# Attention B: GpSimd squares blocks of 3584 columns behind each pair's signs, with one block of 2048 at the end

## The diff under test

The length of the first eight blocks goes from 3072 to 3584 columns (`T` is 2048). They cover 28672 of the 30720 columns that GpSimd squares, in place of 24576, and one block of 2048 is left behind them in place of one of 4096 and one of 2048. A head has 9 blocks in place of 10. The wait of each block for signs is as before. The number of blocks that a pair's root waits for (`squares_of`) follows from the lengths: 2, 3, 4, 6, 7, 8, 9, 10 before and 2, 3, 4, 5, 6, 7, 8, 9 after.

```diff
@@ -1583,7 +1583,7 @@
             n_runs, n_bank_parts = len(runs), len(bank_parts)
-            beside_clips, pair_cols = 3 * T // 2, 2 * T
+            beside_clips, pair_cols = 7 * T // 4, 2 * T
             early = [(k * beside_clips, (k + 1) * beside_clips) for k in range(PAIRS)]
             by_pool = (NT - 1) * T
             squares = early + [(c, min(c + pair_cols, by_pool)) for c in range(PAIRS * beside_clips, by_pool, pair_cols)]
```

## The computation

```python
x = x + attn_a(layernorm(x)); x = x + ffn(layernorm(x))
x = x + attn_b(layernorm(x)); x = x + ffn(layernorm(x))

def attn_b(x, w_qkv, b_qkv, w_out, b_out):
    q, k, v = split(x @ w_qkv.T + b_qkv)            # to heads; q and k to unit length
    cos = einsum('bhsd,bhtd->bhst', q, k)
    g_dist = arccos(clip(cos, -1 + 1e-7, 1 - 1e-7))
    attn_score = (1.0 + g_dist) ** -3.2
    n_r, n_c = attn_score.sum(-1), attn_score.sum(-2)
    k_tilde = attn_score / n_r[..., :, None] / n_c[..., None, :]
    probs = k_tilde / maximum(k_tilde.sum(-1, keepdims=True), 1e-12)
    return (einsum('bhst,bhtd->bhsd', probs, v) -> (b, s, 256)) @ w_out.T + b_out
```

## The kernel as it stood

| | |
|---|---|
| timed runs before | 2917.84 and 2986.4 us (median 2952.12) |
| profiled execution, its own time | 2913.73 us |
| its span (slowest core; all 2903.7 to 2912.0) | 2912.0 us |
| VectorE (DVE) busy | 2567.0 us, 88% |
| ScalarE (ACT) busy | 2370.4 us, 81% |
| TensorE (PE) busy | 2141.1 us, 74% |
| GpSimd (POOL) busy | 941.4 us, 32% |
| squares on GpSimd (L1837), 150 blocks | 794.8 us |
| signs (L1756), 128 | 336.2 us |
| from one head's first block to the next head's (1679.71 to 1804.51) | 124.80 us |

### Profiler output for the unedited kernel

One profiled execution on the slowest core, in us unless ns is written; L12 is line 12 of the kernel. 1 busy time (PEld: TensorE's weight loads), 2 busy tenths in 40 slices (PEclk: granted clock), 3 DMA queues, 4 the chain that ended last, 5 costly groups with the idle time before them and its releaser, 6 DMA issues. The chain is left out here.

```text
span 2912.0 us, 29489 instructions; the slowest of 8 cores (2903.7 to 2912.0 us)
## 1 busy us (share of the span) xinstructions
PE 2141.1 (74%) x10276; PEld 753.4 (26%) x10276; DVE 2567.0 (88%) x3526; ACT 2370.4 (81%) x2074; POOL 941.4 (32%) x560
## 2 busy tenths in 40 slices
PE   5999998799666766767676676766767676676746
PEld 3222222454312221222222222221222222222213
DVE  3888888568599999999999999999999999999933
ACT  1377776412288999999999999999999999999991
POOL 1122223101101533526244271533526244271500
PEclk8699999899868987888888888887888888888887
DMA  2000000101100000000000000000000000000001
GB/s 86 18 18 15 18 15 10 46 1 42 57 12 11 1 11 11 1 11 1 11 11 1 11 1 11 1 11 11 1 11 1 11 11 1 11 1 0 1 1 42
DMA packets 28375, 39.67 MB, mean 14 GB/s; under 512 B 5893, under 2 KB 23237, under 8 KB 28229
## 3 DMA queue, kind: packets, MB, share of 16 engines
q1 hardware_dynamic: 28085, 37.69, 4.6%
q10 hardware_dynamic: 144, 0.10, 0.0%
HBM read 27.62 MB, written 9.96 MB: 13 GB/s over the span
## 5 line engine op out<-in xcount | busy, mean ns | idle before, releaser
L1837 POOL TENSOR_TENSOR ab_f<-ab_f 128x3072 f32<-128x3072 f32 (+2 forms) x150 | 794.8, 5307 | 1148.1 <-DVE ab_neg L1756 1148.1
L1750 DVE TENSOR_SCALAR ab_f<-ab_psC 128x1024 f32<-128x1024 f32 (+1 forms) x614 | 597.7, 1034 | 34.3 <-PE ab_psC L1668 19.1
L1766 DVE TENSOR_TENSOR ab_f<-ab_psC,ab_f 128x1024 f32<-128x1024 f32 (+1 forms) x615 | 590.4, 1035 | 4.6 <-PE ab_psC L1672 3.0
L1697 PE MATMUL ab_psX<-ab_f,ab_per_right 128*128 128x512 f32 x640 | 364.4, 652 | 291.0 <-ACT ab_f L1867 290.7
L1668 PE MATMUL ab_psC<-ab_qs,ab_ks 97*128 97x512 bf16 (+1 forms) x1024 | 404.7, 434 | 158.7 <-DVE ab_f L1750 107.8
L1668 PE MATMUL ab_psC<-X 97*128 97x512 bf16 (+1 forms) x1024 | 396.7, 424 | 134.3 <-DVE ab_f L1750 99.9
L1876 ACT ACTIVATE ab_f<-ab_f 128x2048 f32<-128x2048 f32 x256 | 491.9, 1921 | 1.0
L1853 ACT ACTIVATE ab_f<-ab_f 128x4096 f32<-128x4096 f32 x128 | 454.8, 3608 | 23.1 <-POOL ab_f L1837 22.3
L1885 ACT ACTIVATE ab_f<-ab_f 128x4096 f32<-128x4096 f32 x128 | 450.7, 3603 | 1.0 <-DVE ab_f L1766 0.9
L1672 PE MATMUL ab_psC<-ab_neg,ab_two 128*128 128x512 fp8e4 x1024 | 408.8, 399 | 0.0
L589 ACT ACTIVATE aa_pt<-aa_ps 128x512 f32<-128x512 f32 (+3 forms) x640 | 301.3, 541 | 114.2 <-PE aa_ps L616 111.6
(11 more groups left out here) (216 smaller groups left out, 2003.9 us busy)
## 6 DMA issues: line engine op xcount, KB each, us to landing
f_ew<-in_expert_w SPq DMA_DIRECT2D x4, 1024.0 KB
aa_q<-parts_a_q SPq DMA_DIRECT2D x32, 96.0 KB
aa_k<-parts_a_k SPq DMA_DIRECT2D x32, 96.0 KB
parts_b_q<-pb_part SPq DMA_DIRECT2D x24, 128.0 KB
parts_b_k<-pb_part SPq DMA_DIRECT2D x24, 128.0 KB
X<-in_x SPq DMA_DIRECT2D x4, 512.0 KB, 8.5
parts_a_q<-pa_part SPq DMA_DIRECT2D x24, 64.0 KB, 2.0
parts_a_k<-pa_part SPq DMA_DIRECT2D x24, 64.0 KB, 2.0
```

What stands on the lines that cost most here:

```text
L1697: nc.tensor.matmul(psX[k % 2][:], per_right[:], f[:, i, c:c + BANK], start=True, stop=False)
L1750: last = nc.vector.tensor_scalar(place_of(n)[:, a:b, :], cosine, CLIP, -CLIP, ALU.min, ALU.max)
L1766: last = nc.vector.tensor_tensor(place_of(n)[:, a:b, :], numerator, place_of(n)[:, a:b, :], ALU.mult)
L1837: nc.gpsimd.tensor_tensor(cols, cols, cols, ALU.mult).then_inc(squared, 1)
```

## On the chip

Change in run time: +2.6%.

The changed kernel took 3001.87 us (median of 11 runs, 2994.71 to 3046.72); the kernel before, over its 10 runs by then, 2933.43 us (2911.81 to 2986.4). The ratio is 1.0262, 95% interval 1.0204 to 1.0319: slower. This ratio leaves out the executions in which the cores of a die ran markedly late at a lower granted clock, so it is not quite that of the two medians (1.0233).

The account below looks back on a forecast made before the run. VectorE and ScalarE were both taken as close to full in attention B, with VectorE then setting the pace. 5.95 minus 1.15 gave net 4.8 us a head, 72 us over 15 heads: about 2914 to 2986 us, range 2945 to 3003.

Parts of the forecast that it names:

- The signs stand still, they do not run slower: Attention B, VectorE's signs beside GpSimd's block: no headway until the block ends, read from 0.38 us longer for 0.52 us overlap.
- GpSimd's gap of 2.23 us: Attention B, between GpSimd's blocks: each gap is exactly one run of VectorE's signs, so block and signs alternate.
- the rival of merely slower signs: Signs beside a block only run slower: about 0.3 us a pair, 2 us a head, near 2920 us; chance within 2%: 0.25.
- 7 x 0.85 = 5.95 us a head: Attention B, VectorE: seven pairs a head have a block running when their signs start, each costing 0.85 us more.
- Minus 1.15 us a head for the wait that goes away: Attention B: VectorE's wait for ScalarE's powers, 1.15 us a head, vanishes because VectorE comes later.
- The seventh root comes at nearly the same time: ScalarE's seventh root: tail shrinks from 12.3 to 6.2 us, but the signs end 5.95 us later, so nothing is gained.
- the shorter tail: Behind the last signs, ahead of the seventh root: the tail shrinks from 12.3 to 6.2 us.
- From about 2914 us to 2986 us: Whole kernel: net 4.8 us a head over 15 heads, 72 us, added to about 2914 us.

## Review

### Why the direction and the mechanism held and the size did not

The main cause: VectorE's signs of a pair (the instruction that marks the negative cosines of two tiles) make no headway while GpSimd squares a block. They stand still until it ends and are done 2.15 us after it. Between the end of one pair's signs, where the block starts, and the start of the next pair's, VectorE has 4.9 us of other work. A block of 3072 columns (5.31 us) outlasts that by a little, one of 3584 (6.16 us) by 0.85 us more. So the signs went from 2.67 to 3.52 us and the cycle of a pair from 7.54 to 8.39 us. Seven pairs of a head meet it: 5.97 us a head on the engine that sets the pace. With the changed kernel's nine blocks left as they are and only the length that each squares cut from 3584 to 3072 columns, the signs were back at 2.67 us and the kernel took 2891.45 us in place of 3001.87 (the spans of core 7: 2889.2 in place of 2986.4).

**The signs stand still, they do not run slower.** The prediction read this from one number, 0.38 us more for an overlap of 0.52 us. It holds at all three lengths at which signs meet a block: they took 2.67, 3.52 and 4.37 us behind blocks of 5.31, 6.16 and 7.01 us, for overlaps of 0.52, 1.37 and 2.22 us. At half speed they could have taken 3.5 us at most. Behind a block of 4.45 us, which ends before they start, they took 2.29 us. The Trainium skill states the lock (SBUF — State Buffer, section Who interferes with whom): a VectorE instruction in a two-port mode and GpSimd share one pair of ports as an exclusive lock for the whole instruction, and the loser blocks instead of slowing down. The durations here agree; no run shows the ports themselves. The signs, from SBUF to SBUF, pass 4096 elements in 2.29 us, and they block; the clips, out of PSUM, pass 1024 in 1.21 us and keep their time beside a block.

Two readings beside this step were off. The prediction said that GpSimd's gap of 2.23 us is exactly one run of the signs; it is 2.15 us of signs behind the block and 0.08 us more, where the whole signs took 2.67 us. And it priced the rival of merely slower signs at 0.3 us a pair, too low by its own row: 0.38 us for 0.52 us of overlap makes 0.62 us for 0.85 us more, or 4.3 us a head in place of 2.

**7 x 0.85 = 5.95 us a head.** Right to the hundredths: from a head's first to its eighth block it was 52.75 us before (1678.42 to 1731.17) and 58.72 after (1707.48 to 1766.20), 5.97 us more. The eighth block of before, on core 7, joined with the two behind it:

```profile
1731.17 15.84 POOL L1837 TENSOR_TENSOR ab_f<-ab_f 128x3072 f32<-128x3072 f32 x3 [2.23 <-DVE ab_neg L1756]
```

**Minus 1.15 us a head for the wait that goes away.** This term was too large. VectorE's wait for ScalarE's powers did go (15.9 us in all before, none after), but the rest of a head, from its eighth block to the next head's first, fell only from 72.05 to 71.39 us, by 0.66 (by 0.5 in the mean of all heads). New waits took much of the rest. VectorE now reaches the scaled values that a head's products need (L1786) late, and TensorE has nothing to do until then. Its clock was at 1.00 from 1822 us on, while it still worked, fell to 0.50 within the gap, and was still there when it resumed. Its timeline on core 7 after, and windows around that place:

```profile
1828.09 1.08 PE L1709 MATMUL ab_sums<-ab_f,ab_vst 128*32 128x128 f32 x16 [5.29 <-DVE ab_vst L1786]
1829.10 2.08 PE L1697 MATMUL ab_psX<-ab_f,ab_per_right 128*128 128x512 f32 x2
```

```profile
1828.00:1829.00 1.00, 0.91 (x16) 0.66 (x16) 0.00 (x0) 0.11 (x2) 0.00 (x0) 0.50 0.00 0
1829.00:1831.00 2.00, 2.00 (x7) 0.69 (x4) 1.77 (x3) 0.00 (x0) 0.00 (x0) 0.50 0.00 0
1831.00:1832.00 1.00, 1.00 (x4) 0.47 (x3) 0.65 (x1) 0.36 (x1) 0.00 (x0) 0.62 0.07 16
```

Before, TensorE was idle for 0.88 us at the same place and its products found the full clock:

```profile
1793.80 0.65 PE L1709 MATMUL ab_sums<-ab_f,ab_vst 128*32 128x128 f32 x16 [0.88 <-DVE ab_vst L1786]
```

```profile
1794.00:1796.00 2.00, 2.00 (x21) 0.76 (x13) 1.50 (x3) 2.00 (x2) 0.00 (x0) 1.00 0.00 0
```

So the first products took 1.08 in place of 0.65 us, and the next clips came later: VectorE waited 34.2 us in its clips after (18.0 + 16.2), 20.6 before (14.8 + 5.8), 0.9 us more a head. A head came out 5.3 us longer, 5.5 in the mean (130.29 against 124.80), not 4.8. With only 3072 columns of each block squared, TensorE was idle for 1.94 us at this place and its products found the clock at 1.00, as before the change. That the long gap lowered the clock, and that the clock made these waits, is read from such rows; no run kept TensorE busy there to test it.

**The seventh root comes at nearly the same time, nothing is gained from ScalarE.** The prediction had the squares ahead of that root ready at about the same time, the shorter tail against the later signs. They were: 64.9 us behind the head's first block after, 65.1 before; ScalarE itself came to this root 66.0 us behind that block. Nothing was gained beside the longer blocks, since VectorE had become the limit: ScalarE's 22.3 us of waits for the squares vanished, and its waits for TensorE grew by 81 us. But the shorter tail does have a worth of its own. With the nine blocks kept and only 3072 columns squared in each of the first eight (4096 columns a head left out), the span of core 7 fell from 2910.8 to 2889.2 us, 0.7%, and a mean head took 123.35 against 124.80 us (from the first block of the first head to that of the last, over 14 heads): 1.45 us, about the whole of ScalarE's 1.47 us of waiting. So in the kernel before, ScalarE's wait was on the path too, and removing it was worth nothing only because the signs grew.

**From about 2914 us to 2986 us.** Here the prediction failed: in the level that it added its growth to. It started from the profiled execution (2913.73 us), near the lower of two timed runs that lay 69 us apart (2917.84 and 2986.4), and not from the median given for before (2952.12 us; 2933.43 over ten runs). Against that median, 2986 us says only 1.1% slower, where 2.6% was measured; the same 72 us on 2914 us are 2.5%. The growth itself was a little small, by the term for the wait that goes away (1.15 us a head said, 0.5 to 0.7 net of the new waits measured): on core 7, from the first block to the end, it was 80.0 us (2061.2 in place of 1981.2), and 82.9 us between the lowest times (2911.81 and 2994.71), in place of 72. That is about half of the 16 us by which the median after, 3001.87 us, lies above the time forecast; the rest is that this median lies 7 us above its own lowest time. That the median still fell into the range was close, by 1 us (3003). A change should be sized as a ratio. A time laid on a median of two such runs is no safer: 2.5% on 2952.12 us makes 3025 us, 23 too many.

### What to carry to other kernels

Look at every pair of a GpSimd instruction and a fast SBUF-to-SBUF instruction of VectorE that alternate. If the VectorE instruction takes longer than it does alone and ends a fixed time behind the GpSimd one (here 2.15 us), it stands still for it, and an engine that looks 32% busy is part of the critical cycle. GpSimd's gap is then about one run of the other instruction (here 2.23 and 2.29 us), which by itself proves nothing. Size GpSimd's blocks to end within VectorE's other work between two such instructions (here 4.9 us, and 4.45 us blocks cost nothing), and give the rest of the work to stretches in which VectorE does other work: its products of tangents, with one input from PSUM, took 1.21 us each beside a block as elsewhere. No run here moved the rest of the squares there; the one with blocks of 4.45 us left it undone. Before removing a wait by making its neighbour longer, add up the cycle on both engines.

### What the runs showed of the hardware

- Signs that start beside a running block end 2.15 us after it, 0.14 us less than their 2.29 us alone. It looks as if part of their start runs while they stand still; the rows show only the sum. The same 2.15 us came with overlaps of 0.52, 1.37, 2.22 and 1.33 us.
- TensorE, left idle for 5.29 us by a late VectorE, ran its next matmuls at the granted clock of 0.50 (1.2 GHz) until about 1831 us, where 0.88 us of idle time had left it at 1.00 (2.4 GHz). Earlier in the same head, after 13.51 us of idle time (17.77 before the change), it also began at 0.50. Two matmuls on the half angles took 2.08 in place of 1.13 us. So TensorE, busy 74% of the span before the change, took back part of what the vanished wait had saved.
- GpSimd's squares keep their time while VectorE clips beside them or its signs stand still: on core 7 after the change they took 6.16 us at the median and 6.162 at most over 120 blocks.
